# Router logits from 16-bit products in a query bank, behind the first transposes

## The chip, the cores and the metric

The kernel runs on one core of a Trainium2 chip. The metric is the device time of one execution in microseconds. Five engines work side by side and meet only at semaphores: TensorE (PE in the profile, its weight loads PEld), ScalarE (ACT), VectorE (DVE), GpSimd (POOL) and SyncE (SP, which only issues DMAs here). PSUM, into which TensorE writes, has eight banks of 512 f32 values on each of 128 partitions.

## What is computed

4096 rows of 256 numbers are layer-normed; the normed rows go through a linear attention (relu instead of softmax) and through a mixture of experts with a router. The result is the sum of input, attention and experts.

```python
xn = _layernorm(x)
# attention, 8 batches of 512 rows
q, k, v = split(xn @ W_qkv.T);  q = relu(q) + EPS;  k = relu(k) + EPS
kv = k.T @ v
z = 1 / (q @ k.sum(0) + EPS)
attn = (q @ kv) * z
a = attn @ W_out.T + b_out
# experts
logits = relu(xn @ Wr1 + br1) @ Wr2 + br2          # 256 -> 64 -> 8
tg, ti = top_k(softmax(logits), 2);  tg = softmax(tg / 2)
out = silu(xn @ Ws1 + bs1) @ Ws2 + bs2
for e in range(8):
    out = out + sum(tg * (ti == e)) * (silu(xn @ We1[e] + be1[e]) @ We2[e] + be2[e])
return x + a + out
```

## The kernel before

**Numbers in two parts.** Nearly every product is done in f16 with both operands split in a high and a low part (`hi`, made by a ScalarE `Copy` with a scale, and `lo`, the rest, made by VectorE as `in0 * scale - hi`). Three products then stand for one: hi x hi, hi x lo, lo x hi (the list `THREE`; with two chunks of 128 channels six matmuls, the list `cam`). Only the second router product is done in f32: `router_logits` (lines 1352 to 1356) multiplies `rr`, the 64 relu'd hidden values of each row, with `wr2s`, 64x8, in f32.

**Stages.** The first stage, up to about 140 us, is the attention and the router logits, batch by batch. After it come the shared expert, the choice of experts, the experts' tiles and the closing sums, up to 696 us. The change touches the first stage alone.

**A batch of the first stage.** The loop runs over batches 0 to 5, two per pass; batch 6 and the last, 7, are written out. In pass b, TensorE finishes the attention of batch b, forms keys and queries of batch b+1 and transposes batch b+2 (`batch`, line 1418): `kxT_product(b)`, with the sixteen one-column matmuls on `even` behind it (line 1392); `router_hidden(b+1)`; the first half of `k_product(b+1)`; `kvo_product(b)`; the second half of `k_product(b+1)`; `router_logits(b+1)`; `num_product(b)`; `transposes(b+2)`, eight of the high and eight of the low parts; `q_product(b+1)`, two halves. Each engine has its own order written out by hand, in a function named `batch` too.

ScalarE: `kxT_hi(b)`, `router(b+1)`, `std(b+2)`, `k_part(b+1, 0)`, `kvo_hi(b)`, `k_part(b+1, 1)`, `x_hi(b+2)`, `chunk(b, 0)`, `xT_hi`, `xT_lo`, `chunk(b, 1)`, `q_part(b+1, 0)`, `q_part(b+1, 1)`. VectorE's order stands in the printed code (line 936) and in the diff.

**What waits for what.** `kvo_product` waits for `kxT_lo`. `num_product` waits for `kvo_lo` of VectorE, which waits for `kvo_hi` of ScalarE, which waits for `kvo_product`. The second eight transposes wait for `x_lo` of VectorE (line 883), which waits for `x_hi` of ScalarE (line 612), which waits for `norm` of VectorE (line 877). `kxT_product(b)` waits for the last `attend` of the batch before. `scale` (lines 866 to 870) waits for ScalarE's `std`, and that for `variance`.

**Banks.** Q_B = (0, 1), KV_B = (2, 3), KT_B = 4, KO_B = (5, 6), N_B = 7. The router's hidden product and its logits both go to N_B, to which the last quarter of `num_product` also writes, so that quarter waits for the logits to be read. R_B, the bank of the routing tables later on, is Q_B[1].

**Weights.** While this stage runs, two chunks of expert weights a batch (f32, 128x1024) come in through two stage halves: POOL issues the DMA, ScalarE writes the high part, VectorE the low (`chunk`, line 826 through `split_lo`), and POOL loads the half again once the low part is done.

**The opening.** `keep_warm` runs small matmuls until the first rows are there. Then TensorE does the router product of batch 0, keys, logits, `v_out_product`, the first query half, the transposes of batch 1 (which wait for ScalarE's key parts, line 638) and the second query half.

## Time and profile before

| | us |
|---|---|
| median of 3 runs | 699.05 (697.64 to 703.43) |
| the profiled execution's own time | 697.65 |
| its span in the trace | 695.8 |
| TensorE matmul busy | 686.1 (99%) |
| VectorE busy | 365.0 (52%) |
| ScalarE busy | 396.0 (57%) |
| GpSimd busy | 221.1 (32%) |

The span lies between the first and the last instruction of the profiled execution; its own time is 1.85 us longer. Busy shares are means over stages with different limits. Matmuls are pipelined: a row of the timeline gives the start of a group's first matmul and how long the group lasts up to the modelled end of its last, and the next group starts before that end. The time a block costs TensorE is therefore the distance from its start to the start of the next.

### The profile page before, as it was taken

How to read it: one execution, taken by the hardware profiler on the slowest of the kernel's cores; microseconds unless marked ns; L12 is line 12 of the kernel's file. 1: busy time of each engine (PE TensorE's matmuls, PEld its weight loads, DVE VectorE, ACT ScalarE, POOL GpSimd, SP SyncE). 2: the span in 40 equal slices, each digit the busy share in tenths (PEclk: the TensorE clock that was granted, in tenths of full speed). 3: DMA queues.
4: the chain of work that ended last, by engine and by line, in shares of the span. 5: the costliest groups of instructions: out<-in, count | busy, mean ns of one | idle time of the engine just before them, and what ended most of it. 6: DMA issues, size and time to landing. Idle time of an engine off the chain costs nothing.

```text
span 695.8 us, 19791 instructions
## 1 busy us (share of the span) xinstructions
PE 686.1 (99%) x6424; PEld 595.8 (86%) x6425; DVE 365.0 (52%) x730; ACT 396.0 (57%) x825; POOL 221.1 (32%) x327
## 2 busy tenths in 40 slices
PE   7999999999999999999999999999999999999997
PEld 6777777888898888888888888888888888888886
DVE  7788888698977633323323323323323322247666
ACT  5777776686775754554554544644644635455542
POOL 1000004111114345545445445445444434221110
PEclk9999999999999999999999999999999999999999
DMA  7467766764754823223223223223223123348764
GB/s 255 176 229 236 251 211 235 229 200 150 250 194 140 175 76 83 75 68 83 75 68 83 75 68 83 74 69 80 74 66 83 55 55 77 107 132 279 240 188 177
DMA packets 75351, 96.09 MB, mean 138 GB/s; under 512 B 43952, under 2 KB 52272, under 8 KB 75184
## 3 DMA queue, kind: packets, MB, share of 16 engines
q1 hardware_dynamic: 61056, 49.28, 24.0%
q0 software_dynamic: 14256, 46.28, 21.3%
q8 instruction: 26, 0.43, 0.3%
q14 instruction: 13, 0.11, 0.0%
HBM read 58.04 MB, written 28.18 MB: 124 GB/s over the span
## 4 chain that ended last, share of the span: by engine, by line
PE 88%; DVE 7%; ACT 2%; issue 1%; DMA 0%; DVEq 0%; SPq 0%; ACTq 0%
PE bank L1519 38%; PE bank L1483 34%; PE bank L1494 3%; PE bank L1387 2%; PE bank L1361 2%; PE bank L1410 2%; PE bank L1369 2%; PE bank L1399 1%; PE bank L1349 1%; PE bank L1341 1%; PE bank L1355 1%; DVE hidden_parts L1129 1%; DVE weight_stage L1278 1%; DVE normed L877 1%; ACT normed_parts L612 0%
## 5 line engine op out<-in xcount | busy, mean ns | idle before, releaser
L1519 PE MATMUL bank<-expert_weights,hidden_parts 128*128 (+1 forms) x2472 | 278.8, 273 | 0.6 <-DVE hidden_parts L1129 0.5
L735 ACT ACTIVATE hidden<-bank,b_columns 128x256 f32<-128x256 f32 x384 | 160.6, 473 | 198.4 <-PE bank L1483 195.7
L1519 PEld LDWEIGHTS bank<-expert_weights,hidden_parts 128*128 128x128 f16 x2472 | 240.1, 98 | 30.6 <-DVE hidden_parts L1129 0.8
L1483 PE MATMUL bank<-tile_rows_T,expert_weights 128*128 128x256 f16 x2304 | 259.4, 273 | 0.0
L1483 PEld LDWEIGHTS bank<-tile_rows_T,expert_weights 128*128 (+1 forms) x2304 | 225.0, 98 | 26.4
L1129 DVE SCALAR_TENSOR_TENSOR hidden_parts<-hidden,hidden_parts 128x512 f16<-128x512 f32 x192 | 127.5, 690 | 166.1 <-ACT hidden_parts L740 166.1
L740 ACT ACTIVATE hidden_parts<-hidden 128x512 f16<-128x512 f32 x192 | 116.1, 633 | 0.0
L539 POOL DMA_INDIRECT expert_out_scratch<-y_rows,scatter_rows x64 | 71.9, 1123 | 53.6 <-POOL scatter_rows L535 53.6
L523 POOL DMA_INDIRECT tile_rows<-rows_scratch,gather_rows x64 | 66.2, 1035 | 39.8 <-POOL gather_rows L518 24.5
L1151 DVE SCALAR_TENSOR_TENSOR y_rows<-bank,b_rows 128x512 f32<-128x512 f32 x32 | 22.1, 692 | 82.5 <-PE bank L1519 82.5
L535 POOL COPY scatter_rows<-list_places 128x1 int32 (+1 forms) x64 | 13.2, 206 | 84.1 <-DMA expert_out_scratch<-y_rows,scatter_rows 42.6
L460 POOL DMA_DIRECT2D weight_stage<-in_wts x12 | 6.3, 528 | 93.6 <-DVE expert_weights L826 90.2
L751 ACT ACTIVATE hidden<-bank,b_columns 128x128 f32<-128x128 f32 x56 | 16.0, 368 | 26.1 <-PE bank L1494 26.1
L1137 DVE SCALAR_TENSOR_TENSOR hidden_parts<-hidden,hidden_parts 128x512 f16<-128x512 f32 x14 | 9.1, 689 | 31.2 <-ACT hidden_parts L756 31.0
L1494 PE MATMUL bank<-tile_rows_T,expert_weights 128*128 128x128 f16 x336 | 25.3, 222 | 0.1
L1494 PEld LDWEIGHTS bank<-tile_rows_T,expert_weights 128*128 x336 | 21.9, 97 | 3.3 <-issue 0.2
L663 ACT ACTIVATE expert_weights<-weight_stage 128x1024 f16<-128x1024 f32 x17 | 17.9, 1066 | 11.5 <-DMA weight_stage<-in_wts 11.5
L836 DVE SCALAR_TENSOR_TENSOR expert_weights<-weight_stage,expert_weights 128x1024 f16<-128x1024 f32 x17 | 20.6, 1219 | 7.3 <-ACT expert_weights L663 7.1
L1369 PE MATMUL bank<-expert_weights,normed_T 128*128 128x256 f16 x192 | 23.7, 273 | 0.2 <-DVE expert_weights L985 0.2
L1410 PE MATMUL bank<-kv_out_parts,q_parts 128*128 128x257 f16 x192 | 22.6, 274 | 0.2 <-DVE kv_out_parts L916 0.2
L1369 PEld LDWEIGHTS bank<-expert_weights,normed_T 128*128 128x128 f16 x192 | 18.0, 98 | 5.2 <-issue 3.2
L1387 PE MATMUL bank<-k_parts,normed_parts 128*128 128x256 f16 x192 | 22.3, 273 | 0.0
(192 smaller groups left out, 557.1 us busy)
## 6 DMA issues: line engine op xcount, KB each, us to landing
weight_stage<-in_wts POOLq DMA_DIRECT2D x25, 512.0 KB, 5.1
expert_weights<-in_x SPq DMA_DIRECT2D x15, 512.0 KB, 5.3
rows_scratch<-normed_parts SPq DMA_DIRECT2D x8, 512.0 KB, 2.9
rows_T_scratch<-normed_T SPq DMA_DIRECT2D x8, 512.0 KB, 6.8
base_scratch<-expert_weights SPq DMA_DIRECT2D x8, 512.0 KB, 4.3
tile_rows_T<-rows_T_scratch SPq DMA_DIRECT2D x16, 256.0 KB, 4.0
weight_stage<-base_scratch SPq DMA_DIRECT2D x16, 256.0 KB, 4.0
expert_rows<-expert_out_scratch POOLq DMA_DIRECT2D x8, 512.0 KB, 5.9
```

Of the source, the lines that this page charges most:

```text
L523: pool.indirect_dma_start(out=xg[:, q, h, :], out_offset=None, in_=rows_d[:, :], in_offset=bass.IndirectOffsetOnAxis(ap=idxc[:, q, h:h + 1 ...
L539: pool.indirect_dma_start(out=ys_d[:, :], out_offset=bass.IndirectOffsetOnAxis(ap=idxs[:, q, h:h + 1], axis=0), in_=ysb[:, q, h * C:(h + 1 ...
L735: ins = A(hb[:, k, i * TILE:(i + 1) * TILE], bank[UP_B[k]][:, i * TILE:(i + 1) * TILE], ACT.Silu, bias=b1s[:, ds(eb + (2 * k + i), 1)], sc ...
L740: A(hs[:, q, 0, 2 * k - 2:2 * k, :].rearrange("p i n -> p (i n)"), hb[:, k - 1, :], ACT.Copy, scale=S_H).then_inc(h_hi, 1)
L1129: V.scalar_tensor_tensor(out=hs[:, q, 1, 2 * k:2 * k + 2, :].rearrange("p i n -> p (i n)"), in0=hb[:, k, :], scalar=S_H, in1=hs[:, q, 0, 2 ...
L1151: V.scalar_tensor_tensor(out=ysb[:, q, :].rearrange("p (h c) -> p h c", h=2), in0=bank[Y_B[q]][:, :].rearrange("p (h c) -> p h c", h=2), s ...
L1369: ins = mm(bank[KV_B[i]][:, t % 2 * C:(t % 2 + 1) * C], xT[:, q, a, c, t * P:(t + 1) * P], Wa[:, c, m, C:2 * C], start=(n == 0), stop=(n = ...
L1387: ins = mm(bank[KT_B][:, h * C:(h + 1) * C], xhl[:, q, t, a, h * P:(h + 1) * P], ks[:, m, t, :], start=(n == 0), stop=(n == 3 * TB - 1))
L1410: ins = mm(bank[to[t]][:, 0:C + 1], qs[:, a, c, t * P:(t + 1) * P], kvo[:, m, c, 0:C + 1], start=(n == 0), stop=(n == 5))
L1483: ins = mm(bank[UP_B[k]][:, i * TILE:(i + 1) * TILE], Wt[:, ds(e4 + c, 1), a, col:col + P].rearrange("p a n -> p (a n)"), xt[:, q, 2 * m + ...
L1494: ins = mm(bank[UP_B[2 * (1 - q) + k]][:, i * P:(i + 1) * P], Wt[:, ds(e4 + c, 1), a, col:col + P].rearrange("p a n -> p (a n)"), xt[:, q, ...
L1519: ins = mm(bank[Y_B[q]][:, h * C:(h + 1) * C], hs[:, q, a, i, h * P:(h + 1) * P], Wt[:, ds(e4 + (2 + i // 4), 1), m, i % 4 * C:(i % 4 + 1) ...
```

## The change

The second router product is made of f16 parts. The first router weight is given twice side by side, so that the hidden product fills all 128 partitions, with the 64 hidden values twice (partitions 0 to 63 and 64 to 127). ScalarE makes the relu on 128 partitions and then a scaled f16 `Copy` of all of it to `rh`; VectorE's new `router_lo` overwrites the lower copy, partitions 64 to 127, with the rest. The second router weight is given twice too, one below the other, and split in `Wr2` (high and low part). Eight matmuls (four row blocks, two weight parts) of 8 columns then sum all four products. They write to R_B, a query bank, and VectorE's logits add scales the sum back.

On TensorE the logits stand between the first and the second eight transposes, `num_product` waits for the relu instead of the logits add, and the second query half waits for the logits add. On VectorE `kvo_lo` comes ahead of the first `k_part`, `router_lo` comes behind the second `k_part`, the logits add behind `x_lo`, and the second weight chunk ahead of the first query part. The opening and batch 6 are changed to match, and two new small splits of `Wr2` come in the opening.

```diff
--- before.py
+++ after.py
@@ -102,7 +102,7 @@
         xT = sb(pa, "normed_T", [P, 2, 2, 2, SEQ], f16)
         xn = sb(pa, "normed", [P, TB, C], f32)
         xhl = sb(pa, "normed_parts", [P, 2, TB, 2, C], f16)
-        rr = sb(pa, "router_hidden", [HID, SEQ], f32)
+        rr = sb(pa, "router_hidden", [P, SEQ], f32)
         qr = sb(pa, "q_relu", [P, 2, SEQ], f32)
         qs = sb(pa, "q_parts", [P, 2, 2, SEQ], f16)
         kr = sb(pa, "k_relu", [P, 2, 2 * C], f32)
@@ -110,10 +110,9 @@
         Wvo = sb(pa, "v_out_weights", [P, 2, 2, C], f16)
         kxT = sb(pa, "kx_parts", [P, 2, 2, C], f16)
         kvo = sb(pa, "kv_out_parts", [P, 2, 2, C + 4], f16)
-        Wrf = sb(pa, "router_w1_f32", [P, 2, HID], f32)
-        Wr = sb(pa, "router_w1", [P, 2, 2, HID], f16)
-        wr2s = sb(pa, "router_w2", [HID, E], f32)
-        br1s = sb(pa, "router_b1", [HID, 1], f32)
+        Wrf = sb(pa, "router_w1_f32", [P, 2, 2 * HID], f32)
+        wr2s = sb(pa, "router_w2", [P, E], f32)
+        br1s = sb(pa, "router_b1", [P, 1], f32)
         even = sb(pa, "k_sum_scale", [P, 1], f16)
         st = sb(pa, "bn_stats", [P, 2, TB, 6], f32)
         mv = sb(pa, "mean_var_steps", [P, 5, TB], f32)
@@ -186,6 +185,8 @@
         posf, pint, pos_i = carve([NG, 2], f32), carve([2, NG * 2], i32), carve([NG * 2], i32)
         before, ones = carve([P], f16), carve([P], f16)
         ranks = carve([NG + 1, E], f32)
+        rh, Wr2 = carve([SEQ], f16), carve([2, E], f16)
+        Wr = carve([4, 2 * HID], f16).rearrange("p (a c) h -> p a c h", a=2)
         assert at[0] <= (NCH - SCR) * 2 * CHUNK
         ta = tm[:, 0:NG * E].rearrange("p (g e) -> p g e", e=E)
         cmp_m = tm.rearrange("p (k e m) -> p k e m", e=E, m=16)
@@ -218,6 +219,7 @@
         stats_d, aggr_d, var_d, sd_d = sem("bn_stats_done"), sem("mean_var_step"), sem("var_done"), sem("std_done")
         nw_d, xn_d, xhi_d, xlo_d = sem("newton_step"), sem("normed_done"), sem("normed_hi_done"), sem("normed_lo_done")
         tr_d, xth_d, xtl_d = sem("transposed"), sem("xT_hi_done"), sem("xT_lo_done")
+        w2r_hi, w2r_lo, r_hi, r_lo = sem("router_weight2_hi"), sem("router_weight2_lo"), sem("router_hidden_hi"), sem("router_hidden_lo")
         hid_d, r_d, lg_ps, lg_d = sem("router_hidden_done"), sem("router_relu_done"), sem("logits_product"), sem("logits_done")
         q_ps, qr_d, q_hi, q_lo = sem("q_product"), sem("q_relu_done"), sem("q_hi_done"), sem("q_lo_done")
         kv_ps, kr_d, kv_hi, kv_lo = sem("kv_product"), sem("k_relu_done"), sem("kv_hi_done"), sem("kv_lo_done")
@@ -618,7 +620,10 @@
 
             def router(b):
                 act.wait_ge(hid_d, b + 1)
-                A(rr[:, :], bank[N_B][0:HID, :], ACT.Relu, bias=br1s[:, 0:1], scale=1.0 / (S_X * S_W)).then_inc(r_d, 1)
+                A(rr[:, :], bank[N_B][:, :], ACT.Relu, bias=br1s[:, 0:1], scale=1.0 / (S_X * S_W)).then_inc(r_d, 1)
+                act.wait_ge(r_d, b + 1)
+                act.wait_ge(lg_ps, b)
+                A(rh, rr[:, :], ACT.Copy, scale=S_H).then_inc(r_hi, 1)
 
             def xT_lo(b, q):
                 act.wait_ge(tr_d, b * 2 + 2)
@@ -691,6 +696,7 @@
             act.wait_ge(w_in[1], 16)
             A(Wa[:, 1, 0, C:2 * C], stage[:, 1, C:2 * C], ACT.Copy, scale=S_W).then_inc(wk_hi, 1)
             act.wait_ge(small_in, 64)
+            A(Wr2[:, 0, :], wr2s[:, :], ACT.Copy, scale=S_W).then_inc(w2r_hi, 1)
             router(0)
             A(Wa[:, 1, 0, 0:C], stage[:, 1, 0:C], ACT.Copy, scale=S_W)
             A(Wa[:, 1, 0, 2 * C:CHUNK], stage[:, 1, 2 * C:CHUNK], ACT.Copy, scale=S_W).then_inc(w_hi, 1)
@@ -884,8 +890,15 @@
 
             def logits(b):
                 dve.wait_ge(lg_ps, b + 1)
-                V.tensor_tensor(L[:, ds(b * TB, TB), :], bank[N_B][:, 0:TB * E].rearrange("p (t e) -> p t e", e=E),
-                                br2s.rearrange("p (a e) -> p a e", a=1).to_broadcast([P, TB, E]), ALU.add).then_inc(lg_d, 1)
+                V.scalar_tensor_tensor(out=L[:, ds(b * TB, TB), :], in0=bank[R_B][:, 0:TB * E].rearrange("p (t e) -> p t e", e=E),
+                                       scalar=1.0 / (S_H * S_W), in1=br2s.rearrange("p (a e) -> p a e", a=1).to_broadcast([P, TB, E]),
+                                       op0=ALU.mult, op1=ALU.add).then_inc(lg_d, 1)
+
+            def router_lo(b):
+
+                dve.wait_ge(r_hi, b + 1)
+                V.scalar_tensor_tensor(out=rh[HID:P, :], in0=rr[HID:P, :], scalar=S_H, in1=rh[HID:P, :],
+                                       op0=ALU.mult, op1=ALU.subtract).then_inc(r_lo, 1)
 
             def q_part(b, h):
                 dve.wait_ge(q_hi, b * 2 + h + 1)
@@ -939,16 +952,17 @@
                 kxT_lo(b)
                 variance(b + 2, q)
                 scale(b + 2, q)
+                kvo_lo(b)
                 k_part(b + 1, 0)
-                kvo_lo(b)
                 norm(b + 2, q)
                 k_part(b + 1, 1)
+                router_lo(b + 1)
+                x_lo(b + 2, q)
                 logits(b + 1)
-                x_lo(b + 2, q)
                 attend(b, q, g)
                 chunk(b, 0)
+                chunk(b, 1)
                 q_part(b + 1, 0)
-                chunk(b, 1)
                 q_part(b + 1, 1)
 
             def norm_half(h, done):
@@ -992,10 +1006,14 @@
                                    in1=Wa[:, 1, 0, 2 * C:CHUNK], op0=ALU.mult, op1=ALU.subtract).then_inc(w_lo, 1)
             scale(1, 1)
             norm(1, 1)
+            dve.wait_ge(w2r_hi, 1)
+            V.scalar_tensor_tensor(out=Wr2[:, 1, :], in0=wr2s[:, :], scalar=S_W, in1=Wr2[:, 0, :],
+                                   op0=ALU.mult, op1=ALU.subtract).then_inc(w2r_lo, 1)
+            router_lo(0)
             k_part(0, 0)
-            logits(0)
             x_lo(1, 1)
             k_part(0, 1)
+            logits(0)
             v_out_lo()
             for h in range(2):
                 q_part(0, h)
@@ -1004,12 +1022,13 @@
                     batch(g * 2 + q, q, g)
             b = NB - 2
             kxT_lo(b)
+            kvo_lo(b)
             k_part(b + 1, 0)
-            kvo_lo(b)
+            router_lo(b + 1)
             chunk_lo(12)
             k_part(b + 1, 1)
+            chunk_lo(13)
             logits(b + 1)
-            chunk_lo(13)
             attend(b, 0, b // 2)
             chunk_lo(14)
             for h in range(2):
@@ -1332,9 +1351,9 @@
             mm = nc.tensor.matmul
             cam = [(c, a, m) for c in range(2) for a, m in THREE]
 
-            def transposes(b, q):
-
-                for s in range(2):
+            def transposes(b, q, parts=(0, 1)):
+
+                for s in parts:
                     pe.wait_ge((xhi_d, xlo_d)[s], b + 1)
                     for c in range(2):
                         for t in range(TB):
@@ -1346,17 +1365,21 @@
                 pe.wait_ge(xth_d, b + 1)
                 pe.wait_ge(xtl_d, b + 1)
                 for n, (c, a, m) in enumerate(cam):
-                    ins = mm(bank[N_B][0:HID, :], Wr[:, a, c, :], xT[:, q, m, c, :], start=(n == 0), stop=(n == 5))
+                    ins = mm(bank[N_B][:, :], Wr[:, a, c, :], xT[:, q, m, c, :], start=(n == 0), stop=(n == 5))
                 ins.then_inc(hid_d, 1)
 
             def router_logits(b):
-                pe.wait_ge(r_d, b + 1)
+                pe.wait_ge(r_lo, b + 1)
                 for t in range(TB):
-                    ins = mm(bank[N_B][:, t * E:(t + 1) * E], rr[:, t * P:(t + 1) * P], wr2s[:, :], start=True, stop=True)
+                    for m in range(2):
+                        ins = mm(bank[R_B][:, t * E:(t + 1) * E], rh[:, t * P:(t + 1) * P], Wr2[:, m, :],
+                                 start=(m == 0), stop=(m == 1))
                 ins.then_inc(lg_ps, 1)
 
             def q_product(b, q, halves=(0, 1)):
                 for h in halves:
+                    if Q_B[h] == R_B:
+                        pe.wait_ge(lg_d, b + 1)
                     for n, (c, a, m) in enumerate(cam):
                         ins = mm(bank[Q_B[h]][:, :], Wa[:, c, a, h * P:(h + 1) * P], xT[:, q, m, c, :],
                                  start=(n == 0), stop=(n == 5))
@@ -1400,12 +1423,12 @@
                                  start=(n == 0), stop=(n == 5))
                 ins.then_inc(ko_ps, 1)
 
-            def num_product(b, logits_read, to=NUM_B):
+            def num_product(b, relu_read, to=NUM_B):
                 pe.wait_ge(ko_lo, b + 1)
                 pe.wait_ge(q_lo, b * 2 + 2)
                 for t in range(TB):
-                    if logits_read and t == TB - 1:
-                        pe.wait_ge(lg_d, b + 2)
+                    if relu_read and t == TB - 1:
+                        pe.wait_ge(r_d, b + 2)
                     for n, (c, a, m) in enumerate(cam):
                         ins = mm(bank[to[t]][:, 0:C + 1], qs[:, a, c, t * P:(t + 1) * P],
                                  kvo[:, m, c, 0:C + 1], start=(n == 0), stop=(n == 5))
@@ -1417,11 +1440,13 @@
                 k_product(b + 1, 1 - q, (0,))
                 kvo_product(b)
                 k_product(b + 1, 1 - q, (1,))
-                router_logits(b + 1)
                 num_product(b, True)
                 if norm_ahead:
                     pe.wait_ge(kv_hi, b * 2 + 4)
-                    transposes(b + 2, q)
+                    transposes(b + 2, q, (0,))
+                router_logits(b + 1)
+                if norm_ahead:
+                    transposes(b + 2, q, (1,))
                 q_product(b + 1, 1 - q)
 
             pe.wait_ge(consts_up, 2)
@@ -1449,20 +1474,21 @@
             pe.wait_ge(wr_lo, 1)
             pe.wait_ge(xth_d, 1)
             for n, (c, a) in enumerate((c, a) for c in range(2) for a in range(2)):
-                mm(bank[N_B][0:HID, :], Wr[:, a, c, :], xT[:, 0, 0, c, :], start=(n == 0), stop=False)
+                mm(bank[N_B][:, :], Wr[:, a, c, :], xT[:, 0, 0, c, :], start=(n == 0), stop=False)
             pe.wait_ge(xtl_d, 1)
             for c in range(2):
-                ins = mm(bank[N_B][0:HID, :], Wr[:, 0, c, :], xT[:, 0, 1, c, :], start=False, stop=(c == 1))
+                ins = mm(bank[N_B][:, :], Wr[:, 0, c, :], xT[:, 0, 1, c, :], start=False, stop=(c == 1))
             ins.then_inc(hid_d, 1)
             keep_warm(4)
             pe.wait_ge(w_lo, 1)
             pe.wait_ge(wk_lo, 1)
             k_product(0, 0, (0,))
-            router_logits(0)
             k_product(0, 0, (1,))
             pe.wait_ge(w_lo, 2)
             v_out_product()
             q_product(0, 0, (0,))
+            pe.wait_ge(w2r_lo, 1)
+            router_logits(0)
             pe.wait_ge(kv_hi, 2)
             transposes(1, 1)
             q_product(0, 0, (1,))
@@ -1642,9 +1668,9 @@
         "x": a["L0_attn_x"].reshape(ROWS, C),
         "wts": np.concatenate([w1, w2], 1).reshape(NCH, P, CHUNK),
         "wa": np.concatenate([a["L0_attn_W_qkv"][:2 * C].T, a["L0_attn_W_qkv"][2 * C:], a["L0_attn_W_out"].T], 1).reshape(2, P, CHUNK),
-        "wr": a["L0_ffn_Wr1"].reshape(2, P, HID).transpose(1, 0, 2),
-        "br1": a["L0_ffn_br1"].reshape(HID, 1),
-        "wr2": a["L0_ffn_Wr2"],
+        "wr": np.tile(a["L0_ffn_Wr1"].reshape(2, P, HID).transpose(1, 0, 2), (1, 1, 2)),
+        "br1": np.tile(a["L0_ffn_br1"].reshape(HID, 1), (2, 1)),
+        "wr2": np.tile(a["L0_ffn_Wr2"], (2, 1)),
         "br2": a["L0_ffn_br2"].reshape(1, E),
         "b1": b1.reshape((E + 1) * 8, P).T,
         "b2": np.concatenate([a["L0_ffn_bs2"][None], a["L0_ffn_be2"]]).reshape(1, (E + 1) * C),
```

## Rows read from the trace of the kernel before

**Rows 1.** The stages view, first 20 us: length, busy (instructions), clock, DMA share, GB/s.

```profile
0.00:20.00 20.00, 15.44 (x138) 12.18 (x139) 14.49 (x51) 10.84 (x20) 3.02 (x11) 1.00 0.77 267
```

**Rows 2.** TensorE's timeline, batch 0, then two later rows: start, duration, line, what, idle before.

```profile
22.20 2.78 PE L1387 MATMUL bank<-k_parts,normed_parts 128*128 128x256 f16 x24
24.82 0.54 PE L1392 MATMUL bank<-k_sum_scale,k_parts 128*128 128x1 f16 x16
25.30 1.48 PE L1349 MATMUL bank<-normed_T,router_w 128*64 128x512 f16 x6
26.71 1.49 PE L1369 MATMUL bank<-expert_weights,normed_T 128*128 128x256 f16 x12
28.03 1.47 PE L1399 MATMUL bank<-v_out_weights,kx_parts 128*128 128x256 f16 x12
29.34 1.48 PE L1369 MATMUL bank<-expert_weights,normed_T 128*128 128x256 f16 x12
30.75 1.05 PE L1355 MATMUL bank<-router_w,router_hidden 64*128 64x8 f32 x8
31.73 2.82 PE L1410 MATMUL bank<-kv_out_parts,q_parts 128*128 128x257 f16 x24
34.39 1.07 PE L1341 MATMUL bank<-ident,normed_parts 128*128 128x128 f16 x16
35.30 2.75 PE L1361 MATMUL bank<-normed_T,expert_weights 128*128 128x512 f16 x12
37.89 2.78 PE L1387 MATMUL bank<-k_parts,normed_parts 128*128 128x256 f16 x24
...
114.31 0.62 PE L1341 MATMUL bank<-ident,normed_parts 128*128 128x128 f16 x8 [0.36 <-DVE normed_parts L883]
...
117.36 2.78 PE L1387 MATMUL bank<-k_parts,normed_parts 128*128 128x256 f16 x24
```

**Rows 3.** VectorE's timeline, middle of batch 0, and `x_lo` of batch 1.

```profile
29.43 0.69 DVE L897 SCALAR_TENSOR_TENSOR k_parts<-k_relu,k_parts 128x512 f16<-128x512 f32 x1 [0.23 <-ACT k_parts L638]
30.24 0.76 DVE L916 SCALAR_TENSOR_TENSOR kv_out_parts<-bank,kv_out_parts 128x257 f16<-128x257 f32 x2
30.91 1.38 DVE L877 TENSOR_SCALAR normed<-expert_weights,mean,scaled_rstd 128x256 f32<-128x256 f32 x4
32.20 0.68 DVE L897 SCALAR_TENSOR_TENSOR k_parts<-k_relu,k_parts 128x512 f16<-128x512 f32 x1
32.81 0.18 DVE L887 TENSOR_TENSOR expert_weights<-bank,expert_weights 128x32 f32 x1
33.56 1.23 DVE L883 TENSOR_TENSOR normed_parts<-normed,normed_parts 128x1024 f16<-128x1024 f32 x1 [0.57 <-ACT normed_parts L612]
...
49.29 1.22 DVE L883 TENSOR_TENSOR normed_parts<-normed,normed_parts 128x1024 f16<-128x1024 f32 x1 [0.42 <-ACT normed_parts L612]
```

**Rows 4.** Timeline of all engines, last batch (7) of the attention.

```profile
134.75 0.54 PE L1392 MATMUL bank<-k_sum_scale,k_parts 128*128 128x1 f16 x16
135.15 1.47 PE L1483 MATMUL bank<-tile_rows_T,expert_weights 128*128 128x256 f16 x12
...
136.46 1.47 PE L1399 MATMUL bank<-v_out_weights,kx_parts 128*128 128x256 f16 x12
...
138.67 0.76 DVE L916 SCALAR_TENSOR_TENSOR kv_out_parts<-bank,kv_out_parts 128x257 f16<-128x257 f32 x2 [0.92 <-ACT kv_out_parts L653]
...
139.49 2.82 PE L1410 MATMUL bank<-kv_out_parts,q_parts 128*128 128x257 f16 x24 [0.24 <-DVE kv_out_parts L916]
```

**Rows 5.** The waits view, 22 to 137 us: us in total, times, longest.

```profile
DVE q_parts L892 <- ACT q_parts L631: 8.7, 8, 2.3
...
ACT std L605 <- DVE var_eps L857: 5.6, 6, 1.1
```

**Rows 6.** ScalarE's timeline: one f16 `Copy` of 128x512.

```profile
38.44 0.63 ACT L631 ACTIVATE q_parts<-q_relu 128x512 f16<-128x512 f32 x1
```

**Rows 7.** Timeline of the weight loads: the transposes in the opening.

```profile
20.00 0.90 PEld L1341 LDWEIGHTS bank<-ident,normed_parts 128*128 128x128 f16 x16 [0.57 <-ACT k_parts L638]
```

## The prediction

> **What bounds the kernel now.** I read the table of stages first. Even in the first 20 us TensorE works 15.44 us at a granted clock of 1.00 [rows 1], and from 22.20 us on the timeline of TensorE shows one block of matmuls starting where the last one ends [rows 2]. So a TensorE microsecond is worth a microsecond as long as nothing else is nearly as late. The timeline of VectorE next to it says how late the others are: `x_lo` of batch 0 starts at 33.56 and takes 1.23 us, so it ends at 34.79, while the transposes that need it (the second eight) are due 8 x 57 ns = 0.46 us after 34.39, at 34.85 [rows 2, 3]. The slack is 0.06 us. In batch 5 it is gone: the second eight start at 114.31, after 0.36 us of waiting on VectorE [rows 2]. Two lines, TensorE's and one through ScalarE and VectorE, run neck and neck. Six batches take 117.36 - 22.20 = 95.16 us, 15.86 each, with 15.69 for batch 0 [rows 2].
>
> **The change on TensorE.** The logits block `router_logits` (eight f32 records) lasts from 30.75 to 31.73, 0.98 us [rows 2]. Eight f16 matmuls of 8 columns are not in the trace. Below: `even`'s sixteen one-column matmuls, 134.75 to 135.15, 25 ns each, 0.20 us for eight [rows 4]. Above: the sixteen 128-column transposes, 0.91 us, 57 ns each, 0.46 us [rows 2]. Eight columns are nearest to one; I take 0.20, a gain of 0.78.
>
> All stationary tiles become 128x128, and that pays at the neighbours. Six 512-column matmuls against the 64-wide weight take 26.71 - 25.30 = 1.41 us, where six of the query product take 2.59 / 2 = 1.30. The key half ahead of the logits takes 1.41 where the twelve equal matmuls ahead of it take 1.31. `even` ahead of the 64-wide block takes 0.48, ahead of a 128-wide one 0.40, and the first key half 1.32 against 1.31 [rows 2, 4]. Together 0.11 + 0.10 + 0.08 + 0.01 = 0.30. Without this bonus the gain would be 0.78. The Trainium skill, "TensorEngine Tiling (Array Packing)", Key Properties, says that switching the tiling mode drains the engine; it would let the bonus come whole, while a reader without it would see only shorter blocks.
>
> TensorE's own sum falls by 1.08, to 15.69 - 1.08 = 14.61 us a batch. If that were all, six batches would give 7.5 us.
>
> **What the moved block covered.** The logits stood between the second key half and `num_product`, which waits for `kvo_lo`. The last batch shows that wait bare: `kvo_product` at 136.46, then ScalarE's `kvo_hi`, VectorE's `kvo_lo` at 138.67 (2.21 later), `num_product` at 139.49 (0.82 later), 3.03 us in all, of which 0.24 is idle [rows 4]. With only the second key half (1.31) behind `kvo_product` (1.31), TensorE comes after 2.62 and stands 0.41 us. Before, it came after 31.73 - 28.03 = 3.70 us, with 0.67 to spare [rows 2]. So 0.41 of 1.08 goes back in each batch, whatever VectorE's order.
>
> **The line through VectorE.** Time is now from a batch's first `kxT_product` matmul. `kvo_product` starts at 2.62 + 0.40 + 1.30 + 1.31 = 5.63, against 28.03 - 22.20 = 5.83 before [rows 2, 4]. Then 2.21 to `kvo_lo`, at 7.84 [rows 4]. Before, `k_part(b+1, 0)` ran while VectorE would have waited for this (29.43 against 30.24), in the change it comes behind; `kvo_lo` holds VectorE 30.91 - 30.24 = 0.67, `k_part` 32.81 - 32.20 = 0.61 [rows 3]. `norm` therefore starts at 9.12, 0.41 later than the 30.91 - 22.20 = 8.71 of batch 0 [rows 2, 3]. From `norm` to `x_lo` it is 33.56 - 30.91 = 2.65 in an even batch, with ScalarE's `x_hi` last; in an odd one VectorE idles 0.42 there instead of 0.57, so 2.50 [rows 3].
>
> The new `router_lo` is a scalar_tensor_tensor of 512 elements on 64 partitions, which the trace does not have. I price it as the same operation on 128 partitions, 0.60 of VectorE's time; if half the partitions cost half it would be 0.3. It fits where VectorE idled before `x_lo` (33.56 - 32.81 = 0.75 and, by the 0.42 of idling plus the logits add of 0.18, 0.60 in batch 1), so it costs nothing; without that gap it would be 0.60 a batch [rows 3].
>
> `x_lo` to the second eight transposes is 1.23 + 0.05 = 1.28, they take 0.46, the query product 2.59 [rows 2, 3]. The period is 9.12 + 2.65 + 1.28 + 0.46 + 2.59 = 16.10 in an even batch, 15.95 in an odd one. Three of each are 96.15 us against 95.16: **+1.0 us**. Of TensorE's 1.08 nothing is left: it stands 0.41 ahead of `num_product` and another 1.0 around the transposes and the logits.
>
> The weight chunk moved ahead of the first query part fills a wait for ScalarE, so VectorE ends its batch about 1 us sooner. Over the stretch these waits are 8.7 us in 8 batches [rows 5]. That is real but idle: the statistics and the scale factors are then done before `kvo_hi` is, and `kvo_lo` waits for it at 7.84 anyway. I price it at nothing; in the order of before it would have bought up to the 0.61 of `k_part`.
>
> ScalarE's new `Copy` of 128x512 costs as its likes do, 0.63 us [rows 6], and stands between router and std, where it idled for the variance 5.6 us in six batches, 0.9 each [rows 5]. Nothing, unless std is late; then 0.1 late is 0.6 us over six batches. The wait of the second query half for the logits add (due about 13.0, needed at 14.7) is covered as well. SP and POOL are moved past nothing; POOL's refill of the second stage half is released 1 us sooner.
>
> **Batch 6** has no transposes, so it could keep 1.08 - 0.41 = 0.67. But VectorE has `router_lo` (0.60) more, and `attend`, for which the next `kxT_product` waits, comes behind it. I price it at 0, between -0.67 and +0.6.
>
> **The opening** has no cover for the copy. ScalarE makes it ahead of the last weight splits, and these feed VectorE's splits, the scale, `norm(1)`, `x_hi` and the key parts for which the transposes at 20.00 wait [rows 7]: 0.63 + 0.04. There VectorE runs `router_lo(0)` ahead of both key parts, and the second query half waits for its logits add: 0.2 more. **+0.9 us.**
>
> **Sum.** 1.0 + 0 + 0.9 = +1.9 us on the profiled execution's 697.65 us (span 695.8 and 1.85 around it): 699.5. The median shown, 699.05, is 1.4 above that execution; from it the sum gives 700.9. I say 700.5.
>
> **Rivals.**
> 1. *TensorE keeps it all.* The trace speaks for it with a granted clock of 1.00 and almost no idling; the slack of 0.06 speaks against. 7.5 + 1.1 - 0.9 = 7.7 us faster: 691.4. Chance 0.07.
> 2. *Only the wait for `kvo_lo` stays*, because `x_lo` is sooner than my line says (a shorter `norm`, a quicker release of `kvo_hi`). Period 15.02: 5.0 + 0.7 - 0.9 = 4.8 faster, 694.2, with 692.5 to 697 around it. Chance 0.18.
> 3. *ScalarE becomes late*: in the new period copy, std and both key parts end about 0.3 us before `kvo_hi` can start, by my count. At 0.3 late a batch 1.8 us more, 702.5; up to 705. Chance 0.08.
> 4. *The clock falls*, the other sign. The gaps of a batch grow to some 1.4 us. In the first 20 us, with 4.56 us idle, the granted clock stayed 1.00 [rows 1], which speaks against. A stretch at 1.2 GHz instead of 2.4 costs as much again as its matmuls take at full clock; from 1.2 us of such work in each of six batches on, it decides: 7.2 us more and 708. Chance 0.04. Beside it, the Trainium skill, "TensorE: Matmul & The Clock Gate", HAM oscillation, warns that idle gaps between bursts of matmuls can put the clock back to half.
>
> The forecast itself (697.5 to 703) has 0.63.
>
> **How the numbers follow.** The range 693.5 to 703.5 takes in most of rival 2, the ends of `router_lo` and batch 6, and the start of rival 3; it leaves out rivals 1 and 4 and the ends of 2 and 3. One per cent is 7 us, about what a measurement of this kernel can tell from no change. Faster by over 1% needs rival 1 (0.07), slower by over 1% rival 4 (0.04); the rest is 0.89.
>
> **What would show it.** Logits block about 0.2 us and the router and key blocks 1.30; `num_product` idle 0.4 us on VectorE's `kvo_lo` in each batch; VectorE idle ahead of `kvo_lo` and none ahead of `x_lo`; the second eight transposes waiting on `x_lo`; `kxT_product` starts 15.95 and 16.10 apart, clock 1.00. Starts 15.0 apart would make the line through VectorE wrong, 14.6 both waits.

## The result, and the profile after

| | before | changed | changed, measured again |
|---|---|---|---|
| median, us | 699.05 | 706.49 (703.43 to 706.82) | 702.09 (701.80 to 704.84) |
| ratio to before, 95% interval | | 1.0093 [1.0066, 1.0119] | 1.0067 [1.0052, 1.0083] |
| profiled execution, its span | 697.65, 695.8 | 706.82, 705.0 | 701.80, 700.0 |

The first two columns were measured side by side, five runs each. The third was measured later, beside the kernel before with a median of 697.91 then, to which its ratio refers. Side by side the medians thus lie 7.44 us apart the first time and 4.18 the second.

The predicted 700.5 (693.5 to 703.5) is too low: the kernel became slower by about 1%, and 706.49 lies outside the range. The profiled execution is 9.2 us longer. Where they are starts with the table of stages of the changed kernel (length, then busy time and instructions of TensorE, its weight loads, VectorE, ScalarE, GpSimd, then granted clock, DMA share, GB/s).

```profile
0.00:20.00 20.00, 15.28 (x130) 12.83 (x131) 13.29 (x50) 10.02 (x19) 3.03 (x11) 1.00 0.76 251
40.00:122.00 82.00, 75.73 (x713) 56.95 (x712) 72.68 (x191) 59.81 (x97) 10.74 (x25) 1.00 0.65 224
164.00:166.00 2.00, 0.67 (x7) 0.61 (x8) 1.86 (x10) 0.00 (x0) 0.00 (x0) 1.00 0.32 97
166.00:168.00 2.00, 2.00 (x12) 1.40 (x10) 2.00 (x5) 0.00 (x0) 0.00 (x0) 0.51 0.03 8
168.00:170.00 2.00, 2.00 (x14) 1.48 (x13) 1.90 (x6) 0.34 (x2) 0.00 (x0) 0.64 0.00 0
```

The clock is 1.00 through the batches and half gone only behind 165 us, outside the stage that the change touches. TensorE's timeline of the changed kernel, batch 2 in full, then the later rows that count:

```profile
56.81 2.78 PE L1410 MATMUL bank<-k_parts,normed_parts 128*128 128x256 f16 x24
59.43 0.54 PE L1415 MATMUL bank<-k_sum_scale,k_parts 128*128 128x1 f16 x16
59.84 1.46 PE L1368 MATMUL bank<-normed_T,expert_weights 128*128 128x512 f16 x6
61.13 1.47 PE L1392 MATMUL bank<-expert_weights,normed_T 128*128 128x256 f16 x12
62.44 1.47 PE L1422 MATMUL bank<-v_out_weights,kx_parts 128*128 128x256 f16 x12
63.75 1.47 PE L1392 MATMUL bank<-expert_weights,normed_T 128*128 128x256 f16 x12
65.53 2.82 PE L1433 MATMUL bank<-kv_out_parts,q_parts 128*128 128x257 f16 x24 [0.31 <-DVE kv_out_parts L929]
68.66 0.62 PE L1360 MATMUL bank<-ident,normed_parts 128*128 128x128 f16 x8 [0.31 <-ACT normed_parts L614]
69.12 0.34 PE L1375 MATMUL bank<-expert_weights 128*128 128x8 f16 x8
70.00 0.62 PE L1360 MATMUL bank<-ident,normed_parts 128*128 128x128 f16 x8 [0.54 <-DVE normed_parts L889]
70.46 2.75 PE L1384 MATMUL bank<-normed_T,expert_weights 128*128 128x512 f16 x12
73.05 2.78 PE L1410 MATMUL bank<-k_parts,normed_parts 128*128 128x256 f16 x24
...
114.72 2.82 PE L1433 MATMUL bank<-kv_out_parts,q_parts 128*128 128x257 f16 x24 [0.80 <-DVE kv_out_parts L929]
...
122.24 2.78 PE L1410 MATMUL bank<-k_parts,normed_parts 128*128 128x256 f16 x24
...
133.54 0.34 PE L1375 MATMUL bank<-expert_weights 128*128 128x8 f16 x8
133.75 3.02 PE L1384 MATMUL bank<-normed_T,expert_weights 128*128 128x512 f16 x12
137.36 2.78 PE L1410 MATMUL bank<-k_parts,normed_parts 128*128 128x256 f16 x24 [0.60 <-DVE expert_weights L947]
...
165.33 7.08 PE L1509 MATMUL bank<-tile_rows_T,expert_weights 128*128 128x256 f16 x48 [2.56 <-DMA tile_rows_T<-rows_T_scratch]
```

Against [rows 2], every block is as short as announced: router and key halves 1.30, logits 0.21 (133.54 to 133.75). But TensorE now stands three times in each of batches 0 to 4, 1.16 us together (0.31, 0.31 and 0.54 here), where before it stood once in the first six, 0.36 in batch 5 [rows 2], and the period, the distance from one batch's `kxT_product` to the next, is 16.24 instead of 15.86. (Idle times count from the modelled end of a matmul. By starts TensorE's own work is 14.63 here, and the three stands cost the other 1.61.) The side that it waits for, VectorE in the same batch:

```profile
64.71 0.76 DVE L929 SCALAR_TENSOR_TENSOR kv_out_parts<-bank,kv_out_parts 128x257 f16<-128x257 f32 x2 [0.93 <-ACT kv_out_parts L658]
65.39 0.68 DVE L910 SCALAR_TENSOR_TENSOR k_parts<-k_relu,k_parts 128x512 f16<-128x512 f32 x1
65.99 1.38 DVE L883 TENSOR_SCALAR normed<-expert_weights,mean,scaled_rstd 128x256 f32<-128x256 f32 x4
67.28 0.69 DVE L910 SCALAR_TENSOR_TENSOR k_parts<-k_relu,k_parts 128x512 f16<-128x512 f32 x1
68.00 0.69 DVE L900 SCALAR_TENSOR_TENSOR expert_weights<-router_hidden,expert_weights 64x512 f16<-64x512 f32 x1
68.72 1.23 DVE L889 TENSOR_TENSOR normed_parts<-normed,normed_parts 128x1024 f16<-128x1024 f32 x1
```

Here is the miss on VectorE's side. From `kvo_lo` on VectorE is never idle, and the new `router_lo` (L900, 64 partitions) starts 0.72 behind the key part and holds `x_lo` 0.72 more. The same operation on all 128 partitions gives way after 0.60 (65.39 to 65.99).

**Where the 9.2 us of the profiled execution lie**, by the starts of `kxT_product` (24.34, ..., 122.24, 137.36) against [rows 2] (22.20, ..., 117.36):

| stretch | before | changed | difference | predicted |
|---|---|---|---|---|
| to the first router product (L1452, now L1477) | 11.46 | 12.58 | +1.12 | 0 |
| from there to batch 0 | 10.74 | 11.76 | +1.02 | +0.9 |
| six batches | 95.16 | 97.90 | +2.74 | +1.0 |
| batch 6 | 14.77 | 15.12 | +0.35 | 0 |
| the rest | | | +3.94 | 0 |

The last row is what remains of the 9.17 between the two executions' own times. Nearly all of it lies at the experts' first block: it stands 2.56 us, at 165.33, and is then 1.68 longer (7.08 against the 5.40 that it took before, at 157.38) at a granted clock of 0.51 and 0.64, less a stand of 0.48 that only the kernel before has behind it. SyncE's queue in the two kernels shows what was late. Changed:

```profile
151.40 0.33 SPq L291 DMA_DIRECT2D base_scratch<-expert_weights  x1
157.88 0.81 SPq L347 DMA_DIRECT2D expert_rows<-base_scratch  x2
159.14 1.23 SPq L335 DMA_DIRECT2D tile_rows_T<-rows_T_scratch  x2
```

Before:

```profile
146.18 0.34 SPq L289 DMA_DIRECT2D base_scratch<-expert_weights  x1
150.81 0.81 SPq L345 DMA_DIRECT2D expert_rows<-base_scratch  x2
```

The loads of the base rows (`expert_rows`) wait until the store of those rows (`base_scratch`) has landed. They are issued 6.48 us after the store here and 4.63 before; the load that TensorE needs, `tile_rows_T`, is queued behind them. The experiments settle whether the change does this.

### The profile page after: what moved, and what is told of

It reads as the page before. It is cut to its first block, busy times and chain, and to the rows that moved or that the text cites. A ratio compares the mean times of both kernels' runs of the same rounds, so it can differ in the third digit from the quotient of the medians.

```text
span 705.0 us, 19820 instructions
## 1 busy us (share of the span) xinstructions
PE 683.9 (97%) x6424; PEld 592.3 (84%) x6425; DVE 370.7 (53%) x739; ACT 402.2 (57%) x834; POOL 221.3 (31%) x327
## 4 chain that ended last, share of the span: by engine, by line
PE 85%; DVE 9%; DMA 2%; ACT 2%; issue 1%; SPq 0%; DVEq 0%; ACTq 0%
PE bank L1545 37%; PE bank L1509 35%; PE bank L1520 3%; PE bank L1410 3%; PE bank L1384 2%; DVE k_parts L910 1%; PE bank L1422 1%; DVE normed L883 1%; DVE normed_parts L889 1%; PE bank L1368 1%; PE bank L1392 1%; DMA base_scratch<-expert_weights 1%; DMA tile_rows_T<-rows_T_scratch 1%; DVE expert_weights L900 1%; DVE kv_out_parts L929 1%
## 5 line engine op out<-in xcount | busy, mean ns | idle before, releaser
L1433 PEld LDWEIGHTS bank<-kv_out_parts,q_parts 128*128 128x128 f16 x192 | 18.0, 97 | 7.3 <-DVE kv_out_parts L929 5.0
```

Of the source, the lines that this page charges most:

```text
L1433: ins = mm(bank[to[t]][:, 0:C + 1], qs[:, a, c, t * P:(t + 1) * P], kvo[:, m, c, 0:C + 1], start=(n == 0), stop=(n == 5))
```

## The experiments

The theory (theory 1 below): VectorE's line from `kvo_product` over `kvo_lo`, `norm`, two `k_part`s and `router_lo` to `x_lo` sets the period, so whatever leaves it pays one for one. Its rivals: TensorE's new order sets it, or ScalarE does; and for what lies outside the batches, that it is chance. Each ratio below refers to the kernel before as measured beside that run; its median was 698.70 for the first four experiments, 697.91 for the next four and 699.33 for the last four. Small differences between medians of different groups are therefore not to be read; the distances within a profile are.

**One key part ahead of `kvo_lo`**, in the loop and in batch 6, fills VectorE's 0.93 us of waiting with the work that stood behind it.

```diff
+                k_part(b + 1, 0)
                 kvo_lo(b)
-                k_part(b + 1, 0)
                 norm(b + 2, q)
```

> The changed kernel with one thing put back: VectorE runs the first key part of the next batch ahead of kvo_lo, in the loop and in batch 6. Theory 1 (the line kvo_lo, key part, norm, x_lo sets the period of the changed kernel, 16.24 us): the key part goes back into the wait for kvo_hi, norm comes 0.61 earlier, the period falls to about 15.6, num_product still waits 0.3 for kvo_lo, and the attention stage is some 4 us shorter than in the changed kernel. Theory 2 (TensorE's own wait for kvo_lo or ScalarE's added Copy sets it): period stays within 0.1 of 16.24.

Measured: 698.45 (ratio 1.0014 [0.9989, 1.0038]). VectorE in batch 2:

```profile
61.39 0.69 DVE L910 SCALAR_TENSOR_TENSOR k_parts<-k_relu,k_parts 128x512 f16<-128x512 f32 x1
62.12 0.76 DVE L929 SCALAR_TENSOR_TENSOR kv_out_parts<-bank,kv_out_parts 128x257 f16<-128x257 f32 x2
62.79 1.37 DVE L883 TENSOR_SCALAR normed<-expert_weights,mean,scaled_rstd 128x256 f32<-128x256 f32 x4
```

The period is 15.57 (54.28 to 69.85), 0.67 less, and six batches take 94.25. `norm` starts 8.51 into the batch instead of 9.18, and from there to `x_lo` it is 2.73 as before the edit. Theory 1 holds: one operation moved is worth 3.65 us over six batches, and batch 6 falls from 15.12 to 14.53 besides. Batch 5 remains longer than the others, 16.44.

**The experts' first rows ahead of the base rows on SyncE.** `rows_in(2)` is issued before the wait for the store.

```diff
                 sp.wait_ge(xT_st[u], (NB // 2 + 1) * 16)
+            rows_in(2, 1, 0)
+            for u in range(2):
                 sp.wait_ge(base_st[u], NB // 2 * 16)
             for J in range(2):
                 base_in(J)
-            for J in range(2, 4):
-                rows_in(J, J // 2, J % 2)
+            rows_in(3, 1, 1)
```

> The changed kernel with SyncE's first load of rows_T for the shared expert (tile 2) put ahead of its wait for the stored base rows and of the two base loads. Theory 1 (the 2.6 us for which TensorE stood at 162.6 us, and the slow stretch of matmuls after it, come from a load queued on SyncE behind the late store of base rows): the stand is gone, the stretch runs at full pace, 3 to 4 us less than the changed kernel's profiled execution; the batches keep their 16.24. Theory 2 (the load itself is slow there, by DMA contention): the stand stays, 1 us or more.

Measured: 702.53 (1.0064 [1.0039, 1.0088]), and the block starts at once and lasts 5.40:

```profile
162.01 5.40 PE L1510 MATMUL bank<-tile_rows_T,expert_weights 128*128 128x256 f16 x48
```

This run alone does not show that the edit removed the stand: the base loads were issued 4.48 us after the store here, and at such a distance the old order doesn't stand either (below). The last run of all does, which holds the same edit: 6.16 us pass there from the store (143.10) to the base loads (149.26), as much as in a kernel below that stands 1.43, and TensorE starts the block at once:

```profile
154.31 5.40 PE L1531 MATMUL bank<-tile_rows_T,expert_weights 128*128 128x256 f16 x48
```

So the stand can be removed at its cause. What that is worth in the median isn't shown, since the changed kernel measured again, below, doesn't stand either and takes 702.09.

**The opening's copy behind ScalarE's first key part.** `router(0)` is split, and only its relu stays ahead.

```diff
-            router(0)
+            router_relu(0)
...
             k_part(0, 0, first=True)
+            router_hi(0)
```

> The changed kernel with ScalarE's f16 Copy of the first router hidden values moved in the opening from ahead of the last weight splits to behind the first key part. Theory 1 (the Copy delays the line of weight splits, scale, norm, x_hi and transposes by its 0.67): the loop's first kxT_product starts 0.6 to 0.7 earlier after the same start of the first transposes. Theory 2 (the opening's 2.1 us loss is the slow pace of TensorE and the later first rows alone): no change beyond these.

Measured: 702.34 (1.0060 [1.0036, 1.0085]). From the first router product to batch 0 it is 22.62 - 11.53 = 11.09 instead of 11.76: 0.67 back, the `Copy`'s 0.63 nearly to the hundredth. The first router product itself starts at 11.53, and in the unedited kernel measured again, below, at 11.51, so the opening's late 12.58 does not come with the change each time. A stand of 1.11 us on the same load as above shows at 162.14.

**The kernel before, with only the weight chunk sooner.** It asks whether this part of VectorE's new order would have paid alone.

```diff
-                q_part(b + 1, 0)
                 chunk(b, 1)
+                q_part(b + 1, 0)
                 q_part(b + 1, 1)
```

> The kernel before with only the second weight chunk put ahead of the first query part on VectorE. Theory 1 (VectorE's line is what makes batches of before longer than 15.69): all six batches start 15.69 apart, 94.1 us for six instead of 95.16, 1 us faster in all. Theory 2 (TensorE alone bounds the kernel before): no change within 0.2 us.

Measured: 697.82 (0.9995 [0.9981, 1.0009]), no change. Six batches take 94.78, 0.38 less than before: the drift of the period from 15.69 to 15.96 is gone (15.68 five times), but TensorE's own 15.68 stays. Batch 5 is longer, 16.40 against 16.21. And in this kernel, with SyncE and TensorE as before, stands the load again:

```profile
158.77 5.41 PE L1483 MATMUL bank<-tile_rows_T,expert_weights 128*128 128x256 f16 x48 [1.43 <-DMA tile_rows_T<-rows_T_scratch]
```

From issue of the store to issue of the base loads it is 6.16 us here, 5.86 in the kernel with the late copy (stand 1.11), 6.48 in the changed one (2.56); in the seven profiles with SyncE's old order that show no stand it lies between 4.60 and 5.54. So the stand comes with a store that lands late, in a kernel of either order.

**The changed kernel again**, unedited.

> The changed kernel as it is, once more, for the spread of its times and for a second trace. Theory 1 (the stand at the second tile of rows, 2.6 us in the first trace, is a matter of when a load lands and comes in some executions only): times spread from about 702.5 (no stand) to 707, and the median lies below 706.5 or at it by chance. Theory 2 (the change brings the stand each time): nearly all times at 705 to 707. In both the batches start 16.24 apart.

Measured: 702.09, and a profile without the stand, with the first router product at 11.51 and `kxT_product` at 23.26, 39.49, ..., 121.14. Opening 11.75, six batches 97.88, batch 6 15.12: the same as in the first profile. Its 701.80 against 697.65 of before is 4.15, of which the opening is 1.0, the batches 2.7, batch 6 0.35. That is what the change costs. The medians measured side by side agree, 702.09 - 697.91 = 4.18. The other 5.0 us of the first profile are a first router product 1.1 later and the 3.8 or so of stand and slow clock; the same kernel runs without them, and the stand also comes in the order of before, so the edit does not bring them each time. Whether it makes them more frequent no run shows: all five runs of the first measurement, from 703.43 up, were above the median of the second. Why is open.

**`router_lo` over all 128 partitions.** ScalarE now copies only partitions 64 to 127, to a tile `rz` of its own, whose partitions 0 to 63 hold zeros. VectorE scales all 128 partitions and subtracts `rz` in one operation: on partitions 0 to 63 that leaves the high part, on 64 to 127 the rest, the same result.

```diff
-                A(rh, rr[:, :], ACT.Copy, scale=S_H).then_inc(r_hi, 1)
+                A(rz[HID:P, :], rr[HID:P, :], ACT.Copy, scale=S_H).then_inc(r_hi, 1)
...
-                V.scalar_tensor_tensor(out=rh[HID:P, :], in0=rr[HID:P, :], scalar=S_H, in1=rh[HID:P, :],
+                V.scalar_tensor_tensor(out=rh, in0=rr[:, :], scalar=S_H, in1=rz,
```

> The changed kernel with router_lo as one operation on all 128 partitions instead of 64 (ScalarE's Copy makes the lower 64 into a tile of its own whose upper 64 are zeros, VectorE writes high part above and rest below in one go; the result is the same). Theory 1 (an operation on half the partitions doesn't overlap its neighbours: in the trace it starts 0.03 after the end of the one before, and the next starts 0.03 after its end, where operations on 128 partitions start 0.08 before it): router_lo takes 0.60 of VectorE's time and x_lo starts 1.21 after the second key part instead of 1.44, periods near 16.0 to 16.1, some 1 us less in all. Theory 2 (the wait or the work of router_lo itself is 0.72): 1.44 and 16.24 stay.

Measured: 700.73 (1.0038 [1.0023, 1.0052]), periods 16.16 and 16.00 (batch 5: 16.54), six batches 97.01.

```profile
65.76 0.69 DVE L913 SCALAR_TENSOR_TENSOR k_parts<-k_relu,k_parts 128x512 f16<-128x512 f32 x1
66.36 0.69 DVE L903 SCALAR_TENSOR_TENSOR expert_weights<-router_hidden,expert_weights 128x512 f16<-128x512 f32 x1
67.11 1.23 DVE L892 TENSOR_TENSOR normed_parts<-normed,normed_parts 128x1024 f16<-128x1024 f32 x1
```

Twice the partitions, and the operation starts 0.60 behind its neighbour instead of 0.72. Behind it `x_lo` waits for ScalarE's `x_hi` here, which ends at 67.08, so the 0.75 to 67.11 is no price of the operation. In an odd batch of the kernel with four edits, below, both distances are 0.60 (78.39, 79.00, 79.60). The form on partitions 64 to 127 is the dearer one.

**`router_lo` in VectorE's gap**, ahead of `kvo_lo`, 64 partitions as in the change.

```diff
+                router_lo(b + 1)
                 kvo_lo(b)
                 k_part(b + 1, 0)
...
-                router_lo(b + 1)
```

> The changed kernel with router_lo put ahead of kvo_lo, where VectorE idles 0.9 us, in the loop and in batch 6. Theory 1 (router_lo lengthens the line from norm to x_lo by what doesn't fit behind x_hi): kvo_lo still starts at 7.90, x_lo comes 0.1 to 0.2 earlier, set by x_hi, periods 16.0 to 16.15, about 0.8 us less over six batches, and up to 0.6 less in batch 6. Theory 2 (x_hi already sets x_lo in the changed kernel): 16.24 stays.

Measured: 701.15 (1.0047 [1.0029, 1.0064]), periods 16.09 and 15.94, batch 5 16.90, six batches 97.02, batch 6 14.28. These are the predicted 16.10 and 15.95 nearly to the hundredth: once `router_lo` is off the line, `x_lo` starts 2.64 after `norm` (64.25 to 66.89) with ScalarE's `x_hi` last, as worked out. Batch 6 gives back 0.84: with `router_lo` behind `kvo_lo` there, the second query half waited 0.27 for the logits add and the next `kxT_product` 0.60 for `attend`, and both waits are gone.

**Key part, rows and late copy together.**

> The changed kernel with the three edits together: key part ahead of kvo_lo, first tile of rows loaded ahead of the base rows, the opening's Copy behind the first key part. Theory 1: the gains add, 4.1 + 0.7 + the stand: batches 15.56 apart, loop start as in the opening experiment, no stand, 697 to 697.8 us, 0.1 to 0.3% under the kernel before. Theory 2 (something later gives it back): 698.5 or more.

Measured: 697.54 (0.9994 [0.9985, 1.0004]): the change is brought back to the time of before. Batches 1 to 4 run at 15.56. Its profile, at 699.67, holds a slow stretch at the end of the opening, which also makes batch 0 longer, 16.38 (stages view, columns as above):

```profile
22.00:24.00 2.00, 1.92 (x11) 0.78 (x8) 1.51 (x4) 1.98 (x3) 0.00 (x0) 0.70 0.79 266
24.00:26.00 2.00, 2.00 (x9) 1.22 (x8) 0.00 (x0) 1.68 (x3) 0.00 (x0) 0.50 0.97 256
```

Two stands of TensorE precede it, 0.41 at 19.89 and 0.84 at 21.07. In the profile of the changed kernel measured again they are 0.41 and 0.83, and the clock there is 1.00, so the stands alone don't decide it.

This profile also has a first router product at 12.58, as the first profile of the changed kernel had, and eight transposes ahead of it that start 107 ns apart (9.83 to 10.68) instead of 57. Its granted clock is 0.57 from 9 to 10 us and 0.50 from 10 to 12. The changed kernel's first profile has the same pace in the same place (9.93 to 10.79) with a granted clock shown as 1.00. That its late 12.58 came from half the clock too is therefore likely, though its own clock column doesn't show it.

**Those three and the 128 partitions.**

> The three edits together and router_lo on 128 partitions besides. Theory 1 (with the key part back, x_lo is 11.30 after a batch's first matmul, 0.13 to 0.23 later than x_hi allows, all of it router_lo on 64 partitions): periods 15.35 to 15.5 instead of 15.56, about 0.9 us less over six batches than with three edits, 696.0 to 697.0 us. Theory 2 (TensorE's wait for kvo_lo sets the period now): 15.56 stays.

Measured: 695.67 (0.9950 [0.9926, 0.9973]), faster than before. Periods 15.49 and 15.33, batch 5 16.30; without the 0.72 steps TensorE stands 0.24 on `kvo_lo` and 0.33 or 0.19 on `x_lo`.

**GpSimd's constants of the routing in two pieces**, behind the chunks of batches 1 and 3 instead of all behind batch 5 (the loop over the chunks cut in three, `Fori(0, 2)`, `(2, 4)` and `(4, 6)`, with the memsets and first three iotas between the first two and the other four between the last two). It asks for the stand of 0.80 at 114.72, where the other batches have 0.31. VectorE in the changed kernel there:

```profile
110.28 1.55 DVE L859 TENSOR_SCALAR mean<-mean_var_steps 128x4 f32<-128x4 f32 x1
110.36 1.47 DVE L860 TENSOR_TENSOR mean_var_steps<-mean_var_steps 128x4 f32<-128x4 f32 x1
110.43 1.41 DVE L861 TENSOR_SCALAR mean_var_steps<-mean_var_steps 128x4 f32<-128x4 f32 x1
```

GpSimd beside it, then ScalarE behind it:

```profile
109.54 3.74 POOL L484 IOTA expert_weights<- 128x256 f32 x7
112.07 0.21 ACT L607 ACTIVATE std<-var_eps 128x4 f32<-128x4 f32 x1 [0.69 <-DVE var_eps L863]
```

ScalarE's std starts 6.55 into the batch instead of 5.78 in batch 2, the key part and `kvo_hi` stand in its queue behind it, and `kvo_hi` starts at 7.62 instead of 7.14. That is the 0.48 by which `kvo_lo` and TensorE are later.

> The changed kernel with GpSimd's routing constants (five memsets, a select, seven iotas, one scaling), which it makes in one piece at batch 5, made in two pieces, at batches 1 and 3. Theory 1 (while an iota runs, a small VectorE operation waits it out: 1.5 us instead of 0.16 at batch 5, of which 0.9 lies in VectorE's idle time): batch 5 starts the next one 16.24 later instead of 16.72, and the two halves, at under 0.9 us each, cost nothing: 0.5 us less in all. Theory 2 (the longer batch 5 has another cause, a load or the loop's end): 16.72 stays.

Measured: 703.23 (1.0049 [1.0018, 1.0079]); batch 5 is 16.23 like the others and six batches take 97.40, so 0.5 us leaves the trace. The four later iotas still take 2.99 us in batch 3 and hold a `tensor_scalar` for 0.39, which costs the period nothing. The median doesn't resolve it.

**`router_lo` in the gap and TensorE in the order of before**: the kernel with `router_lo` ahead of `kvo_lo`, and in it the logits between second key half and `num_product`, and all sixteen transposes in one piece.

```diff
                 k_product(b + 1, 1 - q, (1,))
+                router_logits(b + 1)
                 num_product(b, True)
...
-                    transposes(b + 2, q, (0,))
-                router_logits(b + 1)
...
-                    transposes(b + 2, q, (1,))
+                    transposes(b + 2, q, (0, 1))
```

> The kernel with router_lo ahead of kvo_lo, and TensorE's order of before on top: the f16 logits between the second key half and num_product, both halves of the transposes in one piece. Theory 1 (once VectorE's line sets the period, TensorE's order is worth nothing): the wait for kvo_lo shrinks from 0.24 by the 0.2 of the logits, the wait for x_lo grows by as much, the periods stay at 15.93 and 16.09, time within 0.3 us of that kernel. Theory 2 (the moved logits cost the 0.41 themselves): periods 0.2 to 0.4 shorter, 1.2 to 2.4 us in all.

Measured: 700.49 (1.0025 [0.9992, 1.0058]), periods 16.08 and 15.94 again. TensorE's rows of batch 1:

```profile
47.50 0.34 PE L1375 MATMUL bank<-expert_weights 128*128 128x8 f16 x8
47.90 2.82 PE L1433 MATMUL bank<-kv_out_parts,q_parts 128*128 128x257 f16 x24
50.88 0.62 PE L1360 MATMUL bank<-ident,normed_parts 128*128 128x128 f16 x8 [0.16 <-ACT normed_parts L614]
52.14 0.62 PE L1360 MATMUL bank<-ident,normed_parts 128*128 128x128 f16 x8 [0.64 <-DVE normed_parts L889]
```

`num_product` starts 3.02 behind `kvo_product` here (44.88 to 47.90) and in the kernel with `router_lo` in the gap alone (60.77 to 63.79): it waits for `kvo_lo` in both, and the logits fill part of that wait. The second eight transposes come 1.26 behind the first in both. In this pair the place of the logits is worth nothing either way: the rival that TensorE's order sets the period falls.

**All five together**: these four and GpSimd's constants in two pieces.

> The four edits together and GpSimd's constants in two pieces besides. Theory 1: another 0.5 to 0.9 us less than the four, from batch 5, 695.3 to 696.5 us, 0.2 to 0.35% under the kernel before. Theory 2 (the halves now meet VectorE where it has no idle time, as the key part fills it): no gain over the four.

Measured: 694.74 (694.54 to 695.67), ratio 0.9934 [0.9912, 0.9957]: faster than both kernels, and each of its six runs is below all eleven of the kernel before beside it (from 697.61). VectorE in batch 2:

```profile
60.38 0.69 DVE L931 SCALAR_TENSOR_TENSOR k_parts<-k_relu,k_parts 128x512 f16<-128x512 f32 x1
60.99 0.75 DVE L950 SCALAR_TENSOR_TENSOR kv_out_parts<-bank,kv_out_parts 128x257 f16<-128x257 f32 x2
61.65 1.37 DVE L904 TENSOR_SCALAR normed<-expert_weights,mean,scaled_rstd 128x256 f32<-128x256 f32 x4
62.94 0.68 DVE L931 SCALAR_TENSOR_TENSOR k_parts<-k_relu,k_parts 128x512 f16<-128x512 f32 x1
63.55 0.68 DVE L921 SCALAR_TENSOR_TENSOR expert_weights<-router_hidden,expert_weights 128x512 f16<-128x512 f32 x1
64.29 1.23 DVE L910 TENSOR_TENSOR normed_parts<-normed,normed_parts 128x1024 f16<-128x1024 f32 x1
```

Six batches take 92.45, 15.41 each, against 14.61 of TensorE's own work; batch 5 is 15.33 like the other odd ones, 0.97 less than with four edits. `x_lo` starts 2.64 behind `norm` (61.65 to 64.29), as it does with `router_lo` out of the line altogether: now ScalarE's `x_hi` is the last again, and what is left lies there and at `kvo_hi`.

## Why the prediction was wrong, step by step

The sum said 1.9 us more; side by side the medians lie 7.44 apart. The change itself accounts for 4.15 of these, by the steps below. What the other 3.3 are is said in the last item, and their cause stays open.

- **TensorE's sum, -1.08 a batch: right.** Logits 0.21, neighbours 1.30. The Trainium skill, "TensorEngine Tiling (Array Packing)", Key Properties, says that a change of tiling mode drains the engine; the blocks next to the former 64-wide ones, 1.41 before [rows 2] and 1.29 to 1.31 now, agree.
- **The wait that the logits had covered, 0.41: right in kind.** It is 0.31 idle, 65.53 - 63.75 - 1.31 = 0.47 by starts, in batches 0 to 4.
- **`kvo_lo` at 7.84, `norm` at 9.12: right.** 64.71 - 56.81 = 7.90 and 9.18, 0.06 later.
- **"It fits where VectorE idled before `x_lo`, so it costs nothing": the step that failed.** The term was `router_lo` at 0.60 beside a gap of 0.75 in an even batch and 0.60 in an odd one. It is 0.72 itself, since on partitions 64 to 127 it starts 0.72 behind its neighbour and holds the next start 0.72, and the operation ahead takes 67.28 - 65.99 = 1.29 whatever the batch. From `norm` to `x_lo` it is 1.29 + 0.72 + 0.72 = 2.73 instead of 2.65 and 2.50, so the period is 9.18 + 2.73 + 1.28 + 0.46 + 2.59 = 16.24 in both. Over three batches of each that is 3 x 0.14 + 3 x 0.29 = 1.3 us, 0.06 a batch of it from the later `kvo_lo`. I had filled the gap to the brim, and the bound above it, more than 0.60, was not in my range. The runs with 128 partitions and with the gap show the two halves of it.
- **Batch 5: missed, 0.48.** `kxT_product` starts 16.72 apart, since GpSimd's iotas hold three small operations of VectorE's variance, and ScalarE's std, key part and `kvo_hi` come later by it. The same constants held VectorE in the kernel before, for less (0.53 at 106.79, 0.61 at 108.41), and `num_product` had no wait there. Where the key part or `router_lo` fills the 0.93, the hold costs more, 0.88 to 0.97 in batch 5.
- **The chunk moved, at nothing: right, with the reason.** VectorE waits 0.93 ahead of `kvo_lo`, and nothing had been moved there; with a key part in that place it was worth 0.67 a batch. I had named up to 0.61 "in the order of before". So taking back the change's own new order on VectorE, `kvo_lo` ahead of the key part, is worth 3.65 in the six batches and 0.59 in batch 6, about all that the change loses. The forecast had it in the sum, as a `norm` 0.41 later, but not as a choice that could be taken back.
- **ScalarE's copy in the batches, at nothing: right.** Std comes later and VectorE waits 0.72 for it, but ahead of the 0.93. Rival 3, ScalarE late, came only in batch 5 and not by the copy but by GpSimd's hold of the variance.
- **Opening +0.9: right**, 1.0 from the first router product on. **Batch 6 at 0: off by 0.35**, inside its bounds; `attend` behind `router_lo` makes `kxT_product` stand 0.60, and the second query half waits 0.27 for the logits add, a wait that I had called covered.
- **Rivals 1 and 2**, the faster ones, fell, as the line through VectorE said. **Rival 4**, the clock, did not come in the batches, with three stands of 1.16 us together in each and a granted clock of 1.00. It came outside the stage, behind 2.56 us of standing, and cost 1.7 us there; behind the stands of 1.11 and 1.43 on the same load in other kernels the clock stayed 1.00. The Trainium skill, "TensorE: Matmul & The Clock Gate", HAM oscillation, has the clock fall for idle gaps between bursts of matmuls: the one long stand agrees, the short ones of the batches did not bring it about.
- **What the sum should have said**: 1.0 + 1.3 + 0.5 = 2.8 for the six batches, 0.35 for batch 6 and 1.0 for the opening, 4.15 in all, which the second profile shows (701.80 - 697.65). On the median shown, 699.05, that is 703.2, inside the range by a hair. The first measurement lies 3.3 above it, and that is what puts it outside. Its profile shows a late opening and the stand on a load, for which my range held no case; why all five of its runs were so slow stays open.
